# Selective-scan tiles of four states by 32 features, summed by four 32-column products

### What does this kernel compute?

```python
def ssm(xc, wx, a_log, dskip):
    proj = xc @ wx
    delta = softplus(proj[..., :D])            # D = 256 features
    Bi, Ci = proj[..., D:D + N], proj[..., D + N:]   # N = 16 states
    A = -exp(a_log)                            # D x N
    def step(h, inp):                          # over T = 512 steps
        h = exp(delta * A) * h + delta * Bi * xt
        y = sum(h * Ci, axis=-1) + dskip * xt
        return h, y
```

### What does the change do?

A tile of the scan now holds four states of 32 features instead of one state of 128. A unit is two such tiles (64 features, four states). Four 32-column products with `sum4` (four stacked 32 x 32 identities) add the four tiles of two units into the four quarters of one half of `yb`. For this, delta and delta times xc are written to DRAM (`put`) and read back with each block of 32 features repeated on four groups of partitions (`spread`, four transfers of 32 partitions for each of the two values and each half of the features). The rows of B and C for two units are four rows, each on 32 partitions, 256 KB instead of 512 KB. There are five state buffers instead of six, the diagonals for the skip term are made anew for every phase, some small tiles share memory, the triangular mask of one attention product comes in as the stationary operand, and all the order tables are new.

```diff
+    Q = P // 4
+    NG = NS // 4
+    NBK = D // Q
-        delta_pad = [sb(f"delta{k}", [P, HF, KC - 1 + T]) for k in range(2)]
-        inp = [sb(f"inp{k}", [P, HF, T]) for k in range(2)]
+        delta_pad = sb("delta_pad", [P, HF, KC - 1 + T])
+        drep = [sb(f"drep{k}", [P, 4, T]) for k in range(2)]
+        urep = [sb(f"urep{k}", [P, 4, T]) for k in range(2)]
-        NR = 6
-        state = [sb(f"state{k}", [P, HF, T]) for k in range(NR)]
-        brow = [sb(f"brow{k}", [P, 2, T]) for k in range(2)]
+        NR = 5
+        state = [sb(f"state{k}", [P, 2, T]) for k in range(NR)]
+        brow = [sb(f"brow{k}", [P, T]) for k in range(2)]
...
+        du_dram = nc.dram_tensor("delta_input", [2, 2, D, T], F32).ap()
...
+                dve.tensor_reduce(sum4[:], ident[:].rearrange("p (j i) -> p i j", i=Q), AX.X, ALU.add)
...
+        def tiles_of(n):
+            return n // 8, n % 8 // 2, 2 * (n % 2)
...
-                 ("act", 19, "split", 1), ("act", 24, "soft"), ("dve", 25, "step"), ("dve", 27, "drive")]
+                 ("act", 19, "split", 1), ("pe", 20, "dl", 1), ("act", 20, "soft"), ("sp", 20, "put", 0),
+                 ("dve", 21, "step"), ("sp", 21, "put", 1), ("sp", 21, "spread", 0), ("dve", 21, "drive")]
+        DURING = [("sp", 8, "spread", 1)]
...
-        UNITS = {"b": -13, "drive": -8, "decay": -3, "scan": -2, "c": -9, "weigh": -4, "sum": 4}
+        UNITS = {"b": -11, "drive": 10, "decay": -3, "scan": -2, "c": -7, "weigh": 14, "sum": 3}
...
+            def m_put(i, l, k):
+                e = RANK[i, l]
+                sp.wait_ge((m_delta, m_inp)[k], e + 1)
+                sp.dma_start(du_dram[e % 2, k].rearrange("(h p) t -> p h t", p=P), (mA[:], delta)[k]
+                             ).then_inc((d_out, u_out)[k], 16)
+
+            def m_spread(i, l, bh):
+                e = RANK[i, l]
+                sp.wait_ge(d_out, 16 * (e + 1))
+                if e > 0:
+                    sp.wait_ge(u_decay, HF * (NS * (e - 1) + 8 * (bh + 1)))
+                for j in range(4):
+                    sp.dma_start(drep[bh][j * Q:(j + 1) * Q], du_dram[e % 2, 0, bh * P:(bh + 1) * P, :].rearrange(
+                        "(b p) t -> p b t", p=Q)).then_inc(d_in[bh], 16)
+                sp.wait_ge(u_out, 16 * (e + 1))
+                if e > 0:
+                    sp.wait_ge(u_driven, NS * (e - 1) + 8 * (bh + 1))
+                for j in range(4):
+                    sp.dma_start(urep[bh][j * Q:(j + 1) * Q], du_dram[e % 2, 1, bh * P:(bh + 1) * P, :].rearrange(
+                        "(b p) t -> p b t", p=Q)).then_inc(u_in[bh], 16)
...
             def u_sum(e, l, n, u, half):
-                if half == 0:
...
-                    pe.wait_ge(u_weighed, u + 1)
-                last = pe.matmul(yb[:, half, :], ident[:], state[u % NR][:, half, :], start=False, stop=(n == NS - 1))
-                if half:
-                    last.then_inc(u_summed, 1)
+                if half or n % 2 == 0:
+                    return
+                bh, g, _ = tiles_of(n)
...
+                pe.wait_ge(u_weighed, u + 1)
+                for k in range(4):
+                    last = pe.matmul(yb[k * Q:(k + 1) * Q, bh, :], sum4[:], state[(u - 1 + k // 2) % NR][:, k % 2, :],
+                                     start=False, stop=(g == NG - 1))
+                last.then_inc(u_summed, 2)
...
             def u_decay_(e, l, n, u, half):
-                if n == 0:
-                    act.wait_ge(m_delta, e + 1)
+                bh, g, b = tiles_of(n)
+                if n % 8 == 0 and half == 0:
+                    act.wait_ge(d_in[bh], 64 * (e + 1))
                 if u > 0:
                     act.wait_ge(u_scanned, HF * (u - 1) + half + 1)
-                act.activation(dk[:, half, 1:T], delta[e % 2][:, half, 1:T], ACT.Exp,
-                               scale=aneg[:, l, half, n:n + 1]).then_inc(u_decay, 1)
+                k = 4 * bh + b + half
+                act.activation(dk[:, half, 1:T], drep[bh][:, b + half, 1:T], ACT.Exp,
+                               scale=aneg[:, l, g, k:k + 1]).then_inc(u_decay, 1)
...
             def u_drive(e, l, n, u, half):
...
                 if u >= NR:
-                    pool.wait_ge(u_summed, u - NR + 1)
+                    pool.wait_ge(u_summed, 2 * ((u - NR) // 2 + 1))
                 pool.wait_ge(b_in[c % 2], 16 * (c // 2 + 1))
-                pool.tensor_tensor(state[u % NR][:], inp[e % 2][:], over_halves(brow[c % 2][:, u % 2, :]),
-                                   ALU.mult).then_inc(u_driven, 1)
+                pool.tensor_tensor(state[u % NR][:], urep[bh][:, b:b + 2, :], over_halves(brow[c % 2][:]), ALU.mult
+                                   ).then_inc(u_driven, 1)
```

More of the change, by code:

```diff
@@ L60, in layered_block_kernel @@
         wxd = sb("wxd", [P, NL, HF, D + 2 * NS])
-        dpd = sb("dpd", [P, NL, HF, P])
+        dpd = sb("dpd", [P, HF, P])
         wout = sb("wout", [P, NL, HF, D])
@@ L81, in layered_block_kernel @@
         dp = sb("dp", [P, NL, HF])
-        aneg = sb("aneg", [P, NL, HF, NS])
-        lns = sb("lns", [P, HF, NE])
-        lnb = sb("lnb", [P, HF, NE])
+        aneg = sb("aneg", [P, NL, NG, NBK])
         b1c = sb("b1c", [P, ET])
@@ L89, in layered_block_kernel @@
         mean_w = sb("mean_w", [P, P])
-        maskq = sb("maskq", [P, P], BF16)
+        sum4 = sb("sum4", [P, Q])
         maskk = sb("maskk", [P, P], BF16)
@@ L94, in layered_block_kernel @@
         epsc = sb("epsc", [P, 3])
-        delta_pad = [sb(f"delta{k}", [P, HF, KC - 1 + T]) for k in range(2)]
-        delta = [d[:, :, KC - 1:KC - 1 + T] for d in delta_pad]
-        inp = [sb(f"inp{k}", [P, HF, T]) for k in range(2)]
+        delta_pad = sb("delta_pad", [P, HF, KC - 1 + T])
+        delta = delta_pad[:, :, KC - 1:KC - 1 + T]
+        drep = [sb(f"drep{k}", [P, 4, T]) for k in range(2)]
+        urep = [sb(f"urep{k}", [P, 4, T]) for k in range(2)]
         sz = [sb(f"sz{k}", [P, HF, T]) for k in range(2)]
@@ L102, in layered_block_kernel @@
         mA = sb("mA", [P, HF, T])
-        rs = sb("rs", [P, T])
-        bcrow = rs[0:2 * NS, :]
-        NR = 6
-        state = [sb(f"state{k}", [P, HF, T]) for k in range(NR)]
-        brow = [sb(f"brow{k}", [P, 2, T]) for k in range(2)]
-        crow = [sb(f"crow{k}", [P, 2, T]) for k in range(2)]
+        rs = xn[:, 1, :]
+        bcrow = xn[0:2 * NS, 0, :]
+        NR = 5
+        state = [sb(f"state{k}", [P, 2, T]) for k in range(NR)]
+        brow = [sb(f"brow{k}", [P, T]) for k in range(2)]
+        crow = [sb(f"crow{k}", [P, T]) for k in range(2)]
         resid = [sb(f"resid{k}", [P, HF, T]) for k in range(3)]
@@ L136, in layered_block_kernel @@
         fin = prob[:, 0:NC * D]
-        mx = sb("mx", [P, NC, NH])
+        lns = prob[:, 0:HF * NE].rearrange("p (h e) -> p h e", h=HF)
+        lnb = prob[:, HF * NE:2 * HF * NE].rearrange("p (h e) -> p h e", h=HF)
+        norms = prob[:, 2 * HF * NE:2 * HF * NE + (NL + 2) * HF].rearrange("p (l h) -> p l h", h=HF)
+        anw = norms[:, NL, :]
+        fnw = norms[:, NL + 1, :]
+        mnw = norms[:, 0:NL, :]
+        mx = partsf[:, NKV * T:NKV * T + NC * NH].rearrange("p (c h) -> p c h", c=NC)
         negm = parts[0:NH, 0, 0, :]
@@ L178, in layered_block_kernel @@
             (b2r[:], b2),
-            (anw[:], half(attn_norm_w[0])),
-            (fnw[:], half(ffn_norm_w[0])),
+            (anw, half(attn_norm_w[0])),
+            (fnw, half(ffn_norm_w[0])),
             (b1c[:], b1.rearrange("(m a) h -> (a h) m", a=P // EH)),
@@ L193, in layered_block_kernel @@
                 (dp[:, :, h], Dp[:, rows].rearrange("l p -> p l")),
-                (aneg[:, :, h, :], A_log[:, rows, :].rearrange("l p n -> p l n")),
             ]
+        for l in range(NL):
+            for n in range(4):
+                loads.append((aneg[n * Q:(n + 1) * Q, l].rearrange("p g b -> p g b"),
+                              A_log[l].rearrange("(b d) (g n) -> n d g b", d=Q, n=4)[n]))
         for j in range(4):
@@ L220, in select @@
                                             pattern=pattern, channel_multiplier=row))
-                for t in (ident, identb, maskq, maskk, sele):
+                for t in (ident, identb, maskk, sele):
                     link(pool.memset(t[:], 0.0))
@@ L260, in _ @@
                 dve.memset(dk[:, :, 0:1], 0.0)
-                for k in range(2):
-                    dve.memset(delta_pad[k][:, :, 0:KC - 1], 0.0)
+                dve.memset(delta_pad[:, :, 0:KC - 1], 0.0)
                 dve.memset(vp[:], 1.0)
@@ L266, in _ @@
                 dve.memset(kst[KR:KR + 1, :, :], 1.0)
-                dve.wait_ge(s_pool0, 7)
+                dve.wait_ge(s_pool0, 6)
                 for e in range(2):
@@ L278, in _ @@
                                                ALU.mult))
-                for l in range(NL):
-                    for h in range(HF):
-                        dve.tensor_scalar(dpd[:, l, h, :], ident[:], dp[:, l, h:h + 1], None, ALU.mult)
```

(131 more changed lines are left out.)

12 lines of the change are left out of this document (removed), and 22 rows, old and new, of the table PLACE.

### What did one profiled run look like?

How to read it: one execution, slowest core, us unless ns; L and a number is a source line. 1 busy time by engine, 2 the same in 40 slices (tenths; PEclk the granted TensorE clock), 3 DMA queues, 4 the chain that set the end, 5 groups by cost and what they waited for, 6 DMA issues and landing times.

```text
span 10937.6 us, 87643 instructions
## 1 busy us (share of the span) xinstructions
PE 9034.4 (83%) x29328; PEld 3744.9 (34%) x29328; DVE 7616.4 (70%) x8163; ACT 5227.9 (48%) x7939; POOL 7467.6 (68%) x3087
## 2 busy tenths in 40 slices
PE   5788888888888888888888888888888888888876
PEld 2333333333333333333333333333333333333322
DVE  2577776777777777767776767777777777677764
ACT  2445445544445454445454455454455444454542
POOL 0576677776777676777776777767676767776785
PEclk8899999999999999999999999999999999999988
DMA  2333333233332333332333332333332333323321
GB/s 45 85 91 92 97 93 101 83 94 88 97 97 91 88 94 92 99 95 87 90 95 93 95 99 86 93 90 97 95 93 85 99 86 101 93 89 90 95 93 66
DMA packets 394324, 993.41 MB, mean 91 GB/s; under 512 B 49848, under 2 KB 184688, under 8 KB 393840
## 3 DMA queue, kind: packets, MB, share of 16 engines
q1 hardware_dynamic: 393872, 987.80, 31.3%
HBM read 909.53 MB, written 78.12 MB: 90 GB/s over the span
## 4 chain that ended last, share of the span: by engine, by line
PE 27%; issue 24%; POOL 22%; DVE 11%; DMA 7%; ACT 7%; SPq 2%; POOLq 0%; DVEq 0%; ACTq 0%
POOL state L1278 12%; POOL state L1266 10%; PE hb L601 6%; PE yb L619 5%; PE mb L601 5%; DMA brow<-bc_rows 5%; PE hb L830 3%; DVE state L1068 2%; PE hb L606 2%; PE hb L707 2%; DVE resid L1117 1%; DMA qk_parts<-parts 1%; DVE parts L1187 1%; DMA crow<-bc_rows 1%; DVE delta L1104 1%
## 5 line engine op out<-in xcount | busy, mean ns | idle before, releaser
L1278 POOL TENSOR_TENSOR state<-inp,brow 128x1024 f32<-128x1024 f32 x1536 | 3835.5, 2497 | 1769.5 <-PE yb L619 892.2
L1266 POOL TENSOR_TENSOR state<-state,crow 128x1024 f32<-128x1024 f32 x1536 | 3720.1, 2422 | 1645.9 <-DVE state L1068 1636.9
L1068 DVE TENSOR_TENSOR_SCAN state<-dk,state 128x512 f32<-128x512 f32 x3072 | 3612.6, 1209 | 998.8 <-ACT dk L858 651.6
L858 ACT ACTIVATE dk<-delta,aneg 128x511 f32<-128x511 f32 x3072 | 2090.7, 688 | 2621.1 <-DVE state L1068 2615.3
L619 PE MATMUL yb<-state,ident 128*128 128x512 f32 x6144 | 3249.7, 640 | 111.7 <-POOL state L1266 111.7
L619 PEld LDWEIGHTS yb<-state,ident 128*128 128x128 f32 x6144 | 1165.3, 203 | 1431.8 <-issue 1216.0
L1193 DVE TENSOR_REDUCE mx<-hb 128x1 f32<-128x128 f32 (+3 forms) x2048 | 842.2, 479 | 379.5 <-PE hb L765 372.3
L601 PE MATMUL mb<-xn,win 128*128 128x512 f32 x1536 | 772.2, 626 | 226.6 <-ACT delta L880 121.1
L763 PE MATMUL hb<-kst,qst 96*128 96x128 bf16 (+3 forms) x2048 | 554.0, 332 | 407.2 <-DMA kst<-qk_parts 309.2
L784 PE MATMUL hb<-qst,kst 128*128 128x512 bf16 (+3 forms) x2048 | 543.3, 319 | 352.8 <-ACT prob L1004 341.8
L1004 ACT ACTIVATE prob<-hb 128x512 f32<-128x512 f32 (+1 forms) x1408 | 714.2, 552 | 152.3 <-PE hb L786 138.6
(11 more groups left out here) (158 smaller groups left out, 10183.2 us busy)
## 6 DMA issues: line engine op xcount, KB each, us to landing
brow<-bc_rows SPq DMA_DIRECT2D x768, 512.0 KB, 3.7
crow<-bc_rows SPq DMA_DIRECT2D x768, 512.0 KB, 4.5
qst<-qk_parts SPq DMA_DIRECT2D x192, 256.0 KB, 9.3
qk_parts<-parts SPq DMA_DIRECT2D x32, 1152.0 KB, 4.8
parts<-in_L_attn_x_dram SPq DMA_DIRECT2D x32, 512.0 KB, 5.4
x_by_feature<-hxn SPq DMA_DIRECT2D x32, 512.0 KB, 2.7
hxn<-x_by_feature SPq DMA_DIRECT2D x32, 512.0 KB, 6.0
out_dram<-prob SPq DMA_DIRECT2D x32, 512.0 KB, 4.2
```

The costliest lines, as they stand in the source:

```text
L858: act.activation(dk[:, half, 1:T], delta[e % 2][:, half, 1:T], ACT.Exp, scale=aneg[:, l, half, n:n + 1]).then_inc(u_decay, 1)
L1068: dve.tensor_tensor_scan(v, dk[:, half, :], v, 0.0, ALU.mult, ALU.add).then_inc(u_scanned, 1)
L1266: pool.tensor_tensor(v[:], v[:], over_halves(crow[c % 2][:, u % 2, :]), ALU.mult).then_inc(u_weighed, 1)
L1278: pool.tensor_tensor(state[u % NR][:], inp[e % 2][:], over_halves(brow[c % 2][:, u % 2, :]), ALU.mult).then_inc(u_driven, 1)
```

### How long did it take before?

| | before |
|---|---|
| median of 3 runs | 10928.61 us |
| profiled execution | 10939.41 us |
| its span | 10937.6 us |
| TensorE busy (weight loads) | 9034.4 us, 83% (3744.9) |
| VectorE busy | 7616.4 us, 70% |
| ScalarE busy | 5227.9 us, 48% |
| GpSimd busy | 7467.6 us, 68% |
| granted TensorE clock, mean | 0.918 |
| DMA moved | 993.41 MB, 31.3% of 16 engines' time |

### Faster or slower?

Change in run time: +6.6%.

The changed kernel takes 11654.11 us (median of 4 runs, 11639.43 to 11657.69) against 10931.81 us of the kernel before in the same runs: ratio 1.0659, 95% interval 1.0641 to 1.0678. It is slower by 722 us; 580 us of gain had been forecast. The profiled execution took 11657.69 us with a span of 11655.9 us.

What follows compares the result with a forecast made beforehand. No one engine bounds the kernel; GpSimd sets the pace inside a phase. Gains of 9 and 4 to 6 us a phase, less 7 to 9 for the round trip, net about 6 us, 96 x 6 = 580 us: 10,350 us, range 9,850 to 11,000.

Steps and rivals of the forecast that it cites:

- four 32-column products run side by side: TensorE's sums: 6144 narrow products at 138 ns instead of 529 ns take about 850 us, relieving TensorE of 2400 us.
- 9 us a phase from waits on sums, 4 to 6 from scans and projections that come sooner: GpSimd's idle time inside a phase: the drive's waits on sums mostly go, and projections queue behind fewer sums.
- freed in pairs: State buffers: five, freed in pairs, were said to give some of the gain back; no size given.
- more than half of the 25 us a phase: TensorE: relieved of 25 us a phase, of which 9 plus 4 to 6 us were counted as gain.
- the round trip of 7 to 9 us a phase: Phase boundary: delta and its product go to DRAM and back before first decay and drive, two legs, 7 to 9 us.
- The way to the other side: Phase boundary: projections wait elsewhere, round trip costs 9 us or more, 5 return: 380 us more, 11,310 us; slower 0.23.

### Why was the prediction wrong?

The forecast was 10,350 us, by 6 us of net gain in each of 96 phases; the kernel took 11654 us.

- *Right: four 32-column products run side by side, and TensorE loses some 2400 us of sums.* They fell from 3250 to 990 us, by 2260. The Trainium skill ("TensorE: Matmul & The Clock Gate", "Part 3: Packing small matmuls — row/col tiling") tells that outputs in separate groups of 32 PSUM partitions let small products run at the same time. The trace agrees: 161 ns a record instead of 529.

- *Wrong, and the step that failed: "9 us a phase from waits on sums, 4 to 6 from scans and projections that come sooner", 13 to 15 us in all.* With nothing sent through DRAM the changed kernel took 11142.0 us, so 2.2 us a phase were lost where these were to come back. The 32-column products alone, added in pairs in the kernel before (six buffers, old order, three quarters of each state's part left out of the sums), made it slower by 3.1%: 11272.6 us instead of some 1,300 us less. GpSimd's waits on sums doubled there, from 892 to 1707 us, while the sums themselves cost a third. The forecast had read these waits as the price of the product. They are the time until the buffer is free, and most of that passes before the product begins: in the kernel before, a unit's sum ends 16.1 us after the unit has been weighed, on average, and for 12.2 of them it has not started, though TensorE waited for weighings only 111.7 us in all. It was at other work of its fixed list. Narrow products added unit by unit cut the 16.1 us to 15.4; that kernel took 10875.3 us (0.7% less), with 858 us of waits on sums. Four tiles of two units can be added at once only when the second unit has been weighed: full products added in pairs, with no relief, took 11872.8 us (8.5% more), with 2457 us of such waits. The forecast named the fewer buffers "freed in pairs" and gave them no price; for the 4 to 6 us from scans and projections it named no row.

- *Behind it, the premise that more than half of the 25 us a phase taken off the busiest engine comes back.* With the transfers left out and eight buffers instead of five, the list of waits shows none of GpSimd on a sum, and TensorE is busy 70%. The kernel still took 11003.1 us, 0.6% more than before: the waits moved to the scans, 2644 us against 1637 us before the change. In one of the longest, two convolutions stand ahead of the scan in VectorE's order, and both wait for projections. There the cheap sums do not set the phase. They are not worthless: put back to full width in the changed kernel, with its adding in pairs, the sums made it 650 us slower.

- *Mis-sized, but not the failed step: the round trip of 7 to 9 us a phase.* It was two transfers of 3.7 us in the sum. In the trace the product is first used 17.6 to 31.6 us after it is done, in four boundaries: the store waits its turn in the one DMA queue, the product's write lands after 8.7 us and the reads after 7.6 us (medians). The second half of the features, fetched from the eighth of 32 slots, waits too; the forecast had not seen it. Together GpSimd waits 18 us a phase. In the kernel's time it is less: with the transfers left out the kernel took 11142.0 us, so 512 us, 5.3 us a phase, depend on them, below the 7 to 9; the rest of the waits moved to the sums (909 to 1870 us). That this came out below the forecast's charge was luck: its two legs of 3.7 us are not the path that the trace shows.

Main cause of the measured outcome: the round trip of delta and its product through DRAM is 512 of the 722 us, shown by leaving it out; the other 210 us stay because the narrow sums, which were to pay for it, do not make up for the adding in pairs that they need. Some 140 of these depend on the buffers, as the kernel with eight of them showed; the last 70 remained there. The same account from the kernel before, as differences of measured ratios: adding in pairs +8.5%, narrow products within pairs -5.4%, new order with five buffers and no round trip -1.2%, round trip +4.7%, in sum +6.6%. The sum closes by construction, and another order of the steps could divide it otherwise.

The way to the other side that the prediction named (the projections wait for other things than TensorE, the whole round trip of 9 us or more lands on each boundary, only 5 us come back: 11,310 us) has the right sign, but not these sizes: the round trip cost 5.3 us a phase, and without it 2.2 us were lost instead of 5 gained. What the projections wait for was not tested by a run of its own.

Open: how the 512 us divide into latency, queue order and traffic (with the transfers kept and issued ahead of need the kernel took 11460.1 us, but its own order made new waits on the rows of B), how much of the relief the lower clock took, and how much of the price of pairs is the buffer held longer. That placing the sums earlier in TensorE's list would bring more than making them narrow is not tested.

### What carries over to other kernels?

Idle time put down to a cheap instruction's result may be waiting for its place in order or for a buffer's release: before making that instruction cheaper, see when it could have started. Batching two units to use the array better holds the first unit's buffer longer, so price the buffers with it. A detour through DRAM costs its place in the queue and the landing of all that is issued with it, at every point where data is first used; here twice a single transfer's median (3.7 us) fell well short of the 17.6 to 31.6 us in the trace.

### What did the hardware show that was not expected?

Relieved of its sums, TensorE took longer for the rest. The sums shrank by 2260 us, its busy time by only 1207 us, with the mean granted clock down from 0.918 to 0.823. Part of the difference is overlap, since records of sums and of other products overlap in time: the records of all its other products cover 6325 us before and 6902 us after, 578 us more for about the same work (128 of its 23184 records are missing after). Stretches of the changed kernel (us, busy us and instructions of each engine, PEclk, DMA share, GB/s) and the timeline of TensorE around them:

```profile
5191.30:5201.40 10.10, 10.05 (x48) 4.15 (x48) 9.22 (x21) 0.00 (x0) 4.30 (x2) 0.50 0.91 169
5201.40:5213.00 11.60, 9.32 (x64) 4.14 (x60) 11.26 (x27) 2.62 (x4) 5.06 (x3) 1.00 0.50 109
```

```profile
5191.35 0.27 PE L816 MATMUL hb<-kst,qst 96*128 96x128 bf16 x1 [15.26 <-DMA kst<-qk_parts]
...
5191.94 0.63 PE L816 MATMUL hb<-kst,qst 96*128 96x512 bf16 x1
...
5199.61 1.93 PE L672 MATMUL yb<-state,sum 128*32 128x512 f32 x8
...
5201.83 0.38 PE L816 MATMUL hb<-kst,qst 96*128 96x512 bf16 x1
```

After 15.26 us without work the clock is at 0.50, the lower level (1.2 GHz), and a product of 512 columns takes 0.63 us; once it is at 1.00 (2.4 GHz) the same product takes 0.38 us. Work taken from TensorE left it idle more often, and other products, among them projections that the next phase waits for, ran slower: the group of the first projection went from 772.2 to 963.2 us busy. The kernel before with nothing changed but the sums (narrow, in pairs) shows the same: a mean clock of 0.830, 914.7 us for that group, and 6893 us for all products but the sums. With full products in pairs the clock was 0.894.
